# Relative attention: other uses of the eight PSUM banks in a model of eight layers on eight cores

**Profiler page.** How to read it: one execution, slowest core, us unless ns; L and a number is a source line. 1 busy time by engine, 2 the same in 40 slices (tenths; PEclk the granted TensorE clock), 3 DMA queues, 4 the chain that set the end, 5 groups by cost and what they waited for, 6 DMA issues and landing times. The chain is left out here.

```text
span 2781.0 us, 50068 instructions; the slowest of 8 cores (2751.3 to 2781.0 us)
## 1 busy us (share of the span) xinstructions
PE 2161.2 (78%) x17330; PEld 1256.9 (45%) x17330; DVE 1914.6 (69%) x3203; ACT 1751.5 (63%) x3536; POOL 1289.2 (46%) x837
## 2 busy tenths in 40 slices
PE   3788888888888877577777776876888889788855
PEld 1444444444444433344444443554555646455532
DVE  2677777777777744699999997126675857667541
ACT  2788788887888755467676764334665646565512
POOL 3554554545545204588888886003242523324120
PEclk7999999999999988799999998787999989899866
DMA  4999999999999900302020100203222221322000
GB/s 123 285 305 298 303 302 301 304 294 294 305 301 306 309 25 4 46 3 38 2 39 2 24 2 10 65 4 105 67 73 72 66 72 49 83 68 67 24 6 19
DMA packets 197255, 352.30 MB, mean 127 GB/s; under 512 B 25862, under 2 KB 44172, under 8 KB 195084
## 3 DMA queue, kind: packets, MB, share of 16 engines
q1 hardware_dynamic: 195564, 346.40, 42.7%
q10 hardware_dynamic: 1440, 2.70, 0.4%
HBM read 161.84 MB, written 142.87 MB: 110 GB/s over the span
## 5 line engine op out<-in xcount | busy, mean ns | idle before, releaser
L673 POOL TENSOR_TENSOR l1a_prob<-l1a_ex,l1a_rec 128x1024 f32<-128x1024 f32 x256 | 514.7, 2011 | 105.0 <-ACT l1a_rec L641 104.9
L1085 DVE CUSTOM_DVE_ANT_0 l0a_s<-l0a_cps_psum,l0a_rel 128x512 f32<-128x512 f32 x512 | 350.5, 685 | 216.3 <-PE l0a_cps_psum L959 152.9
L1057 ACT ACTIVATE l0a_pc<-l0a_pps_psum 128x640 f32<-128x640 f32 x512 | 358.4, 700 | 139.9 <-PE l0a_pps_psum L949 139.7
L1050 ACT ACTIVATE l0a_ex<-l0a_s,l0a_ntop 128x512 f32<-128x512 f32 x512 | 365.8, 715 | 42.3 <-DVE l0a_ntop L1085 39.2
L633 ACT ACTIVATE l1a_ex<-l1a_s_psum 128x1024 f32<-128x1024 f32 x256 | 262.6, 1026 | 194.5 <-PE l1a_s_psum L567 194.2
L1092 DVE COPY l0a_et<-l0a_tps_psum 128x512 f32<-128x512 f32 x512 | 353.1, 690 | 40.2 <-PE l0a_tps_psum L967 37.7
L604 DVE TENSOR_REDUCE l1a_top<-l1a_s_psum 128x128 bf16<-128x1024 f32 x256 | 310.2, 1212 | 25.8 <-PE l1a_s_psum L560 25.8
L967 PE MATMUL l0a_tps_psum<-model_ident,l0a_ex 128*128 128x128 f32 x2048 | 311.7, 275 | 3.4 <-DVE l0a_et L1092 2.4
L611 DVE TENSOR_REDUCE l1a_total<-l1a_ex 128x128 f32<-128x1024 f32 x256 | 309.1, 1207 | 2.4 <-ACT l1a_ex L633 2.4
L883 POOL TENSOR_SCALAR l0a_high<-l0a_x,l0a_marks 128x512 f16<-128x512 f32 x96 | 150.0, 1563 | 310.3 <-ACT l0a_x L1024 310.3
L567 PE MATMUL l1a_s_psum<-l1a_top,l1a_minus 128*128 128x512 bf16 x512 | 156.6, 388 | 160.7 <-DVE l1a_top L604 160.6
(11 more groups left out here) (340 smaller groups left out, 4233.4 us busy)
## 6 DMA issues: line engine op xcount, KB each, us to landing
scratch<-l0a_pc SPq DMA_DIRECT2D x512, 272.0 KB, 5.9
l0a_rel<-scratch SPq DMA_DIRECT2D x128, 1024.0 KB, 9.1
l2fa_swappedk<-l2fa_rawk SPq DMA_DIRECT2D x192, 64.0 KB, 2.0
l2fa_swappedq<-l2fa_rawq SPq DMA_DIRECT2D x192, 64.0 KB, 2.0
l2f_wqkv<-in_L_ffn_Wqkv SPq DMA_DIRECT2D x6, 1536.0 KB
l2f_vev<-l2fa_v SPq DMA_DIRECT2D x48, 128.0 KB, 2.3
l1f_w<-in_L_ffn_w SPq DMA_DIRECT2D x16, 256.0 KB, 6.8
l2f_wo<-in_L_ffn_Wo SPq DMA_DIRECT2D x6, 512.0 KB
```

Of the source, the lines that this page charges most:

```text
L673: nc.gpsimd.tensor_tensor(prob[n % PROBS][:].rearrange("p b q -> p q b"), ex[n % EXS][:], rec[n % EXS][:].rearrange("p (q b) -> p q b", b= ...
L1050: nc.scalar.activation(ex[g % EXS][t][:], s[t][:], ACT.Exp, scale=-1.0, bias=ntop[:, g % 2, t:t + 1]).then_inc(ex_ready, 1)
L1057: nc.scalar.activation(pc[g % KEPT][:, t, :], p_ps[:, first_col:first_col + WIN], ACT.Copy).then_inc(pc_ready, 1)
L1085: nc.vector.tensor_tensor_reduce(s[t][:], c_ps[t % 2][:], rel[g % RINGS][:, t, :], 1.0, 3.0e38, ALU.add, ALU.min, ntop[:, g % 2, t:t + 1]) ...
```

**Timings so far.**

| | before |
|---|---|
| median of 3 runs | 2836.17 us (2773.28 to 2851.98) |
| profiled execution, its own time | 2782.83 us |
| span of the profiled core (slowest of 8) | 2781.0 us |
| all cores' spans | 2751.3 to 2781.0 us |
| PE busy over the span | 2161.2 us (78%) |
| DVE busy | 1914.6 us (69%) |
| ACT busy | 1751.5 us (63%) |
| POOL busy | 1289.2 us (46%) |
| DMA | 352.30 MB, HBM read 161.84 MB, written 142.87 MB |
| position copies to scratch (512) | 272.0 KB each, median 5.9 us to landing |
| slanted reads (128) | 1024.0 KB each, median 9.1 us to landing |

**Computes.**

```python
q, k, v_ = x @ Wq + bq, x @ Wk + bk, x @ Wv + bv        # per head: 512 x 8
p = sinusoid_pos_emb(S) @ Wp + bp
content  = (q + u) @ k.T                                  # 512 x 512 per head
position = _relative_shift((q + v) @ p.T)                 # 512 x 512 per head
attn = softmax((content + position) / sqrt(8), axis=-1)
x = layernorm(x + (attn @ v_) @ Wo + bo)
```

**Modification.** The eight banks are dealt out anew. Position products get two pairs of banks, taken in turn, so a position product waits for the copy of two tiles ago and not of the last. Content products and transposes share a ring of three banks in the order in which TensorE writes them: content, transpose, content, and so on. A content product waits until VectorE has copied an earlier transpose, and a transpose until VectorE has made the score of the content product one step before. The values and the shared jobs use one bank, each waiting for the other's reader. The k job of a group moves from the step after its q job into the same step: q at t = 0, k at t = 2, and ScalarE reads each one t later.

```diff
@@ schedule
+RING = 3
+ALONE = TB + 1 + LAG
+def content_place(n):
+    return n if n < ALONE else 2 * n - ALONE
+def turn_place(n):
+    return ALONE + 1 + 2 * n
+def job_part(i, job):
+    return 0 if i > 0 and job[0] == "q" else 2
...
-        elif r in (4, 8, 12) and b + 1 < B:
-            steps[i] = [("k", b + 1, r // 4 - 1)]
-        elif r == 0 and 1 <= b < B:
-            steps[i] = [("k", b, GROUPS - 1)]
         elif r == 6 and b + 1 < B:
             steps[i] = [("v", b + 1)]
+        if r in (3, 7, 11, 15) and b + 1 < B:
+            steps[i].append(("k", b + 1, r // 4))
@@ banks
-        p_ps = ps("pps", [P, 2 * S])
-        c_ps, t_ps = ([ps(f"{n}ps{u}", [P, S]) for u in range(2)] for n in ("c", "t"))
-        o_ps, m_ps = ps("o", [P, S]), ps("m", [P, S])
+        p_ps = [ps(f"pps{u}", [P, 2 * S]) for u in range(2)]
+        ring = [ps(f"ring{u}", [P, S]) for u in range(RING)]
+        o_ps = m_ps = ps("om", [P, S])
...
+        sums_before = {job: i // MEMBERS for i, jobs in steps.items() for job in jobs if i >= MEMBERS}
+        jobs_before = [sum(len(jobs) for i, jobs in steps.items() if i < MEMBERS * (group + 1)) for group in range(B * GROUPS)]
@@ TensorE
+                def content_bank_free(n):
+                    if n >= ALONE + 2:
+                        pe.wait_ge(et_ready, n - ALONE - 1)
+                    elif n >= ALONE:
+                        pe.wait_ge(s_ready, 2 * n - ALONE - RING + 1)
+                    elif n >= RING:
+                        pe.wait_ge(s_ready, n - RING + 1)
+                def turn_bank_free(n):
+                    if n == 0:
+                        pe.wait_ge(s_ready, ALONE - 1)
+                    elif n + ALONE - 1 < TB * HEADS:
+                        pe.wait_ge(s_ready, n + ALONE)
+                    else:
+                        pe.wait_ge(et_ready, n - RING + 1)
                 def position(g, t):
-                    if TB * g + t >= 1:
-                        pe.wait_ge(pc_ready, TB * g + t)
-                    own = P * (t + 1)
+                    if TB * g + t >= 2:
+                        pe.wait_ge(pc_ready, TB * g + t - 1)
+                    own, out = P * (t + 1), p_ps[t % 2]
...
                 def content(g, t):
-                    if TB * g + t >= 2:
-                        pe.wait_ge(s_ready, TB * g + t - 1)
-                    nc.tensor.matmul(c_ps[t % 2][:], ...
+                    content_bank_free(TB * g + t)
+                    nc.tensor.matmul(ring[content_place(TB * g + t) % RING][:], ...
                 def turn(g, k):
-                    if TB * g + k >= 2:
-                        pe.wait_ge(et_ready, TB * g + k - 1)
+                    turn_bank_free(TB * g + k)
                     for t in range(TB):
-                        done = nc.tensor.transpose(t_ps[k % 2][:, ts(t, P)], ...
+                        done = nc.tensor.transpose(ring[turn_place(TB * g + k) % RING][:, ts(t, P)], ...
                 def values(group, k):
                     if k == 0:
-                        if group >= 1:
-                            pe.wait_ge(osb_ready, group)
+                        pe.wait_ge(used, jobs_before[group])
                 def shared(job):
+                    if job in sums_before:
+                        pe.wait_ge(osb_ready, sums_before[job])
...
-                        if t == 2:
+                        if t == 0 or t == 2:
                             for job in steps.get(i, ()):
-                                shared(job)
+                                if job_part(i, job) == t:
+                                    shared(job)
@@ ScalarE (the position copy reads p_ps[t % 2]; jobs move into the loop over t)
-                    for job in steps.get(i, ()):
-                        shared(job)
+                        for job in steps.get(i, ()):
+                            if t == job_part(i, job) + 1:
+                                shared(job)
@@ VectorE (the score reads, and the copy "turned" reads, its bank of the ring)
```

More of the change, by code:

```diff
@@ L944, in position @@
                         pe.wait_ge(split_ready, operand_at["qv", b, j] + 1)
-                    if TB * g + t >= 1:
-                        pe.wait_ge(pc_ready, TB * g + t)
-                    own = P * (t + 1)
-                    nc.tensor.matmul(p_ps[:, S - own:S], qv[j][:, t * P:(t + 1) * P], pos[g % H][:, 2 + S - own:2 + S], start=True, stop=True)
-                    nc.tensor.matmul(p_ps[:, S:S + WIN - own], qv[j][:, t * P + 1:(t + 1) * P + 1], pos[g % H][:, 1:1 + WIN - own],
+                    if TB * g + t >= 2:
+                        pe.wait_ge(pc_ready, TB * g + t - 1)
+                    own, out = P * (t + 1), p_ps[t % 2]
+                    nc.tensor.matmul(out[:, S - own:S], qv[j][:, t * P:(t + 1) * P], pos[g % H][:, 2 + S - own:2 + S], start=True, stop=True)
+                    nc.tensor.matmul(out[:, S:S + WIN - own], qv[j][:, t * P + 1:(t + 1) * P + 1], pos[g % H][:, 1:1 + WIN - own],
                                      start=True, stop=True).then_inc(p_ready, 1)
@@ L956, in content @@
                         pe.wait_ge(own_k_ready, g + 1)
-                    if TB * g + t >= 2:
-                        pe.wait_ge(s_ready, TB * g + t - 1)
-                    nc.tensor.matmul(c_ps[t % 2][:], qu[j][:, ts(t, P)], own_k[g % OWNS][:], start=True, stop=True).then_inc(c_ready, 1)
+                    content_bank_free(TB * g + t)
+                    nc.tensor.matmul(ring[content_place(TB * g + t) % RING][:], qu[j][:, ts(t, P)], own_k[g % OWNS][:], start=True, stop=True).then_inc(c_ready, 1)
                 def turn(g, k):
@@ L963, in turn @@
                         pe.wait_ge(ex_ready, TB * (g + 1))
-                    if TB * g + k >= 2:
-                        pe.wait_ge(et_ready, TB * g + k - 1)
+                    turn_bank_free(TB * g + k)
                     for t in range(TB):
-                        done = nc.tensor.transpose(t_ps[k % 2][:, ts(t, P)], ex[g % EXS][t][:, ts(k, P)], m.ident[:])
+                        done = nc.tensor.transpose(ring[turn_place(TB * g + k) % RING][:, ts(t, P)], ex[g % EXS][t][:, ts(k, P)], m.ident[:])
                     done.then_inc(t_ready, 1)
@@ L1056, in keep @@
                     first_col = S - P * (t + 1)
-                    nc.scalar.activation(pc[g % KEPT][:, t, :], p_ps[:, first_col:first_col + WIN], ACT.Copy).then_inc(pc_ready, 1)
+                    nc.scalar.activation(pc[g % KEPT][:, t, :], p_ps[t % 2][:, first_col:first_col + WIN], ACT.Copy).then_inc(pc_ready, 1)
                 act.wait_ge(zeroed, KEPT + GROUPS + 2)
@@ L1084, in score @@
                         dve.wait_ge(ex_ready, TB * (g - 1) + t + 1)
-                    nc.vector.tensor_tensor_reduce(s[t][:], c_ps[t % 2][:], rel[g % RINGS][:, t, :], 1.0, 3.0e38, ALU.add, ALU.min,
+                    nc.vector.tensor_tensor_reduce(s[t][:], ring[content_place(TB * g + t) % RING][:], rel[g % RINGS][:, t, :], 1.0, 3.0e38, ALU.add, ALU.min,
                                                    ntop[:, g % 2, t:t + 1]).then_inc(s_ready, 1)
@@ L1091, in turned @@
                         dve.wait_ge(pv_ready, TB * (g // MEMBERS - 1) + k + 1)
-                    nc.vector.tensor_copy(et[g % MEMBERS][k][:], t_ps[k % 2][:]).then_inc(et_ready, 1)
+                    nc.vector.tensor_copy(et[g % MEMBERS][k][:], ring[turn_place(TB * g + k) % RING][:]).then_inc(et_ready, 1)
                 def shared(job):
```

**Predicted.** The prediction took the first layer as bound by its DMA engines, their some 30 idle us limiting the steady gain. From 2836 us, 10 us of smoother copies and 3 us of earlier writes gave 2823 us, between 2755 and 2860.

**Outcome.** Faster: a run takes 0.66% less time than it did.

With the change the kernel takes 2762.61 us (median of 12 runs, 2751.4 to 2793.68). The kernel before, timed beside it, takes 2783.54 us (12 runs). The ratio is 0.9934, 95% interval 0.9914 to 0.9954, so the change saves 0.66%, some 18 us. The 2836.17 us known ahead was the median of three runs, two of which a slower condition of the chip had disturbed; the ratio leaves such runs out.

A forecast was written before the change was run, and what follows sets the result against it.

The forecast's parts named there:

- the bound: First layer: DMA engines, not a PSUM bank, set the pace, busy 0.96 to 0.97 at 301 to 303 GB/s.
- its base: Whole kernel: the time before the change, 2836 us, from which the forecast gain was taken.
- its fill term: Start of the first layer: two pairs of position banks may bring the first writes forward by some 3 us.
- where the wait would go: First layer: most of the removed waiting returns as VectorE's longer wait for the slanted read, 28.4 us before the change.
- The sum: Whole kernel: smoother position copies, 10 us, and earlier first writes, 3 us, taken from 2836 give 2823 us.
- The steady term: First layer's steady part: smoother position copies may fill a third of the DMA engines' some 30 idle us, 10 us.
- left room for that: First layer: VectorE's operations, 0.685 and 0.690 us, leave room for transposes awaiting an earlier score and values awaiting shared jobs.
- the opposite case: Late slanted reads hold VectorE and transposes: 0.69 us exposed a head, 88 us, about 2925 us; slower by over 2%: 0.07.

**Why the prediction was right on the bound and wrong in its base, its fill term and where the wait would go.**

**What bounds the stage.** The prediction read the first layer as bound by its DMA engines, busy 0.96 to 0.97 at some 300 GB/s, with ScalarE and VectorE below. That was right in the main: 35.7 MB of writes added to the changed kernel cost 110 us, 96% of what they take at the measured 312 GB/s, and 90 us of added ScalarE work cost 22. This is why taking away 110 us of the weight loads' waiting for ScalarE (56 us of the matmuls' own) in each 500 us bought 0.66% and no more. The 22 us say that the bound is not pure: they are more than the nothing that a stage bound by DMA alone would show.

**What the gain is, and the main cause.** The gain comes from the second pair of position banks. With every position product made to wait again for the copy just before it, and all else of the change left in, the kernel took 2786.57 us, ratio 1.0008 (0.9985 to 1.0032); the change takes 0.9931 to 0.9934. In the traces the pair acts in two places. In the fill, up to some 60 us, before the DMA engines have work enough, a tile's copy comes every 0.7 us in runs of up to four and not every 1.2 to 1.5 us; the first tile of the fourth head is copied at 54 us and not at 62, and the first head's score ends 7 us earlier: 7 to 8 us. In the steady part the copies come a little sooner and the DMA engines starve less: 305 to 307 GB/s as the mean of the cores against 302, which over some 850 us is 7 to 15 us. With the second pair's lead in the first five heads alone, the time was 2780.25 us, ratio 0.9993, and with it in all but them 2776.7 us, ratio 0.9986: neither place by itself carries the gain. Both carry a part of it: the mean of the 8 cores' spans fell by 3.8 us (± 3) with the first and by 7.2 us (± 3) with the second, and by 19.9 us (± 4) with the whole change.

**The base, the step that failed first.** The prediction took its 13 us off 2836.17 us, the median of three runs of 2773.28, 2836.17 and 2851.98 us, and said 2823. Over 12 runs the kernel before takes 2783.54 us, which lies near the 2782.83 us of the profiled execution. So a forecast meant as a small gain named a time 39 us above the kernel before. The measured 2762.61 lies 60 us under the forecast, 53 of which are the base.

**The sum.** The prediction took 3 us for the earlier first writes and 10 us, a third of the DMA engines' 30 idle us, for the steady part. The term of the fill was mis-sized, 3 us where the traces show 7 to 8. No row of the fill stood behind it: in the slices of 69.5 us the first two, with 123 and 285 GB/s, held it, and in ScalarE's timeline from 41 us on a wait of some 0.8 us in most tiles of 1.5 us would have given, as an estimate, (1.5 - 0.7) us x 16 tiles = 13 us less what the projections take in between. The steady term, 10 us, is within the 7 to 15 that the traces show. Together a gain of 13 us was forecast, a ratio of 0.9954, and 18 were measured, 0.9934. The steady term came out by a share, "a third", for which no row was given, so that it fits is partly luck.

**Where the time went that was taken away.** It was said to come back as a longer wait of VectorE for the slanted read. That was wrong: this wait fell from 28.4 to 10.2 us in the 500 us read. What grew is VectorE's wait for the content product, from 73.1 to 104.7 us, and new is TensorE's wait for the score ahead of transposes, 47.6 us of the weight loads and 36.8 us of the matmuls, since a transpose now needs the bank of the last content product. The time is paid in the ring of three banks and not at the DMA. As forecast, VectorE's two operations left room for that, and the opposite case, one exposed VectorE operation a head or 88 us in all, did not come.

**What stays open.** The parts do not add up in the time of the slowest core: the first five heads alone give 0.9993, all the others alone 0.9986, both 1.0 within their intervals, and together 0.9931. In the mean of the cores they come nearer. Counted from the kernel in which every position product waits for the copy just before it (+1.6 us), the parts give 5.4 and 8.8 us and the whole 21.5; the 7 us that are missing are about as large as their uncertainty. In the one trace with the pairs in the first five heads alone, the first tile of the fourth head was copied 7 us early on the mean of the cores, but cores 2 and 3 moved 293 and 297 GB/s in the steady part and lost more than that. In the trace of the change as first timed, core 4 moved 294 and core 0 309:

```profile
core 0: us, PE busy (x) PEld busy (x) DVE busy (x) ACT busy (x) POOL busy (x), PEclk, DMA share, GB/s
150.00:850.00 700.00, 616.64 (x3831) 328.13 (x3829) 533.96 (x1229) 582.08 (x946) 357.11 (x250) 1.00 0.98 309
...
core 4: us, PE busy (x) PEld busy (x) DVE busy (x) ACT busy (x) POOL busy (x), PEclk, DMA share, GB/s
150.00:850.00 700.00, 600.70 (x3667) 320.77 (x3666) 511.43 (x1175) 557.65 (x903) 342.94 (x239) 0.98 0.96 294
```

Such a loss on a few cores stands in one trace of the change and not in the other, and the slowest core sets the time. In that other trace cores 0, 1, 6 and 7 moved 309 or 310 GB/s and cores 2 to 5 305: neighbours (0 and 1, 2 and 3, and so on) agree to within 1 GB/s, and pairs differ by more. The Trainium skill, "HBM Reference", section "Specifications (TRN2)", says that the two cores of a domain share its bandwidth, with about 358 GB/s for each when both stream. No core here passes 314 GB/s as its mean from 150 to 850 us; cores 2 and 3, or 4 and 5, being slow together would fit a share, but no run here left a core idle, so the cause is not shown. Nor is it shown what the ring of three banks costs or gives by itself; no kernel was run for it. The kernel before with nothing but the moved jobs took 0.9976 (0.9955 to 0.9997), and with the ring, the shared bank and each position product waiting for the copy just before it 1.0008 (0.9985 to 1.0032); the two intervals overlap, so a small gain from the moved jobs and a small cost of the new banks may hide each other.

**What to carry to other kernels.**

Where the DMA engines bound a stage at 0.96 busy, as here, a buffer added between two compute engines can be expected to win no more than the missing few per cent and something of the fill ahead of full load (here 7 to 15 and 7 to 8 us): read both, and read the fill from its own timeline, since its rate is another one. Forecast from the profiled execution's own time where a median of three lies 50 us above it. Here the wait that was removed came back at the next shared buffer, the ring, so look there for it before calling it won.

**What the runs showed of the hardware.**

- The busy share of 0.96 to 0.97 was not the ceiling of the DMA engines. With 13% more bytes they went from 307 to 312 GB/s and to a share of 1.01, so part of the missing 3 to 4% was for lack of work at the right time. (The share counts a packet whole where it starts, so it can pass 1.)
- The cores do not get the same rate. In the same execution of the change as first timed, one core moved 294 GB/s and another 310 from 150 to 850 us, while in the kernel before all eight lay between 300 and 303. Why is not shown: with the lead of the second pair in the first five heads alone, where the steady part waits as before, the cores also spread, from 293 to 303.
- The granted clock of TensorE from 40 to 60 us, one half to 0.68 of full (2.4 GHz) in the kernel before, was 0.80 to 0.84 in the changed one, where TensorE did 49 to 53 products in these 20 us and not 34 to 36. In the kernel before, a position product of 128x256 took 0.40 us at 41.9 us, where the granted clock was one half (1.2 GHz), and 0.28 us at 48.4 us, where it was full.
